# First-norm statistics in three early batches, and two tiles' probabilities turned in other PSUM banks

**Trace summary.** One profiled execution on the slowest core, in us unless ns is written; L12 is line 12 of the kernel. 1 busy time (PEld: TensorE's weight loads), 2 busy tenths in 40 slices (PEclk: granted clock), 3 DMA queues, 4 the chain that ended last, 5 costly groups with the idle time before them and its releaser, 6 DMA issues.

```text
span 147.4 us, 5066 instructions
## 1 busy us (share of the span) xinstructions
PE 135.8 (92%) x1800; PEld 115.4 (78%) x1800; DVE 120.9 (82%) x338; ACT 86.1 (58%) x262; POOL 97.7 (66%) x235
## 2 busy tenths in 40 slices
PE   7949899899999999999999999999999999997953
PEld 7939587589797978797888887888888886875733
DVE  4135578999999999999999999999999989977520
ACT  2317494949393929394857565765758493733510
POOL 1063846397778686868687787868596966467670
PEclk9999999999999999999999999999999999999999
DMA  4981011010201010010101010101000000000000
GB/s 114 310 350 40 7 33 39 1 42 2 60 0 49 9 46 8 18 36 18 36 16 37 0 53 0 53 0 53 0 18 0 18 0 22 0 24 0 18 18 18
DMA packets 5483, 5.77 MB, mean 39 GB/s; under 512 B 608, under 2 KB 4832, under 8 KB 5472
## 3 DMA queue, kind: packets, MB, share of 16 engines
q1 hardware_dynamic: 4896, 4.31, 9.9%
q10 hardware_dynamic: 576, 1.31, 2.6%
HBM read 4.57 MB, written 1.05 MB: 38 GB/s over the span
## 4 chain that ended last, share of the span: by engine, by line
DVE 56%; ACT 14%; issue 13%; POOL 5%; PE 5%; DMA 4%; DVEq 1%; ACTq 0%; POOLq 0%
DVE row_max L473 12%; DVE probs L480 11%; DVE rden L487 7%; ACT probs L307 5%; DVE sg L541 5%; DMA x_all<-x 4%; DVE hu L550 3%; DVE x_all L497 3%; ACT pT L311 2%; DVE x_all L555 2%; ACT hT L327 2%; DVE st L462 2%; DVE x2ln L514 2%; DVE x2l L519 2%; ACT th L319 2%
## 5 line engine op out<-in xcount | busy, mean ns | idle before, releaser
L307 ACT ACTIVATE probs<-probs,rstd 128x512 f32<-128x512 f32 x32 | 22.8, 717 | 16.8 <-DVE probs L480 16.8
L473 DVE TENSOR_REDUCE row_max<-ps_s 128x16 f32<-128x1024 f32 x16 | 19.5, 1216 | 5.4 <-PE ps_s L626 5.4
L228 POOL TENSOR_TENSOR hw<-hu,rw 128x384 f32<-128x384 f32 (+1 forms) x32 | 22.5, 724 | 1.3
L396 POOL TENSOR_TENSOR rstd<-ve,pows 128x1 f32<-128x1 f32 (+1 forms) x32 | 17.9, 558 | 5.4 <-POOL ve L392 3.1
L708 PE MATMUL ps_o<-we,hT 128*128 128x128 f32 x160 | 20.5, 275 | 0.2 <-ACT hT L327 0.2
L634 PE MATMUL ps_s<-cb,probs 128*128 128x128 f32 x128 | 20.0, 279 | 0.6
L480 DVE TENSOR_TENSOR probs<-ps_s,row_max 128x512 f32<-128x512 f32 x32 | 20.4, 680 | 0.1
L708 PEld LDWEIGHTS ps_o<-we,hT 128*128 128x128 f32 x160 | 19.2, 191 | 0.4 <-issue 0.4
L311 ACT COPY pT<-ps_s 128x512 f32<-128x512 f32 x32 | 19.2, 603 | 0.3 <-PE ps_s L634 0.2
L402 POOL TENSOR_TENSOR km<-kT,ca 128x512 f32<-128x512 f32 x16 | 16.7, 1042 | 2.6 <-ACT kT L284 2.6
L315 ACT CAST x2h<-ps_g 128x128 fp32r<-128x128 f32 x16 | 4.3, 266 | 24.1 <-PE ps_g L671 24.1
(11 more groups left out here) (70 smaller groups left out, 318.9 us busy)
## 6 DMA issues: line engine op xcount, KB each, us to landing
ctx<-ctx_x SPq DMA_DIRECT2D x14, 128.0 KB, 2.2
out<-x_all SPq DMA_DIRECT2D x16, 64.0 KB, 1.6
x_all<-x ACTq DMA_DIRECT2D x1, 768.0 KB, 9.6
we<-w_ffn SPq DMA_DIRECT2D x1, 576.0 KB, 9.5
we<-w_ffn SPq DMA_DIRECT2D x1, 388.0 KB, 6.5
ca<-consts_a SPq DMA_DIRECT2D x1, 258.0 KB, 3.4
ctx<-ctx_x ACTq DMA_DIRECT2D x2, 128.0 KB, 5.1
x_all<-x ACTq DMA_DIRECT2D x1, 256.0 KB, 5.6
```

Of the source, the lines that this page charges most:

```text
L228: eng.tensor_tensor(hw[:, part[f]].rearrange("p (e f) -> p e f", f=FE), hu[:, part[f]].rearrange("p (e f) -> p e f", f=FE), rw[:, e0:e1].r ...
L307: act.activation(half, half, ACT.Exp, scale=rstd1[:, bass.ds(t, 1)]).then_inc(probs_ready[c], 1)
L396: pool.tensor_tensor(rstd, ve, pows[:, 0:1], ALU.pow).then_inc(rstd_ready, 1)
L473: dve.tensor_reduce(row_max[:].rearrange("p (q h) -> p q h", h=4), ps_s[:, :, 0:4 * SEQ].rearrange("p q (h k) -> p q h k", k=SEQ), AX.X, A ...
```

**Starting point.**

| | before |
|---|---|
| median of three runs | 149.39 us (149.15 to 149.69) |
| profiled execution | 149.23 us, span 147.4 us |
| granted TensorE clock | 1.00 of full speed |
| PE busy | 135.8 us (92%) |
| DVE busy | 120.9 us (82%) |
| POOL busy | 97.7 us (66%) |
| ACT busy | 86.1 us (58%) |
| chain that ended last | DVE 56%, ACT 14%, issue 13%, POOL 5%, PE 5%, DMA 4% |
| DVE busy in 10 to 20 us, and in 40 to 50 us | 6.43 us, 9.67 us |

**Task.**

```python
# attention: 16 heads of 8, keys and values from ctx (32 x 64 x 128)
x = x + tanh(g_xattn) * (softmax(Q(layernorm(x)) @ K(ctx).T * 8**-0.5) @ V(ctx)) @ w_o.T
# experts: 8 of width 64, the best 2 of a row weighted by a softmax, and a shared one of width 128
h  = layernorm(x)
rw = top-2 softmax of (h @ Wr + bias), zero elsewhere
x  = x + tanh(g_ffn) * (sum_e rw_e * (silu(h @ Wg_e) * (h @ Wu_e)) @ Wd_e + (silu(h @ Sg) * (h @ Su)) @ Sd)
# layernorm(x) = (x - mean) / sqrt(var + 1e-5), no weights
```

**Patch.** Three things are changed together.

- The statistics of the first norm are made for several tiles in a row: tiles 0 to 3 in step -1, 4 to 9 in step 0, 10 to 15 in step 1. DVE does all `bn_stats` of a batch, then all `bn_aggr`, and POOL one addition and one power for the whole batch. From step 2 on no step holds any of them. The load of `x` is cut at the same tiles, and its second part goes out on SyncE's queue, ahead of the expert weights.
- The masked keys of tile 0 are made on DVE, ahead of the first batch, and no longer on POOL.
- The probabilities of tiles 0 and 1 are turned in `ps_g` and `ps_u`, which hold gate and up products from step 2 on. The scores of tile 1 are issued in step 0, ahead of tile 0's transposes, and wait for tile 0's shift (scores less row maximum) in place of the copies. The products of zeros that fill PE's idle time in step 0 are fewer, and go to `ps_o`.

```diff
--- before.py
+++ after.py
@@ -91,9 +91,9 @@
 
         x_all = sbuf("x_all", [P, n_tiles, P])
         ctx = sbuf("ctx", [P, 2, 2, P])
-        st1 = sbuf("st1", [P, 6])
-        mv1 = sbuf("mv1", [P, 2])
-        ve1 = sbuf("ve1", [P, 1])
+        st1 = sbuf("st1", [P, n_tiles, 6])
+        mv1 = sbuf("mv1", [P, n_tiles, 2])
+        ve1 = sbuf("ve1", [P, n_tiles])
         rstd1 = sbuf("rstd1", [P, n_tiles])
         qT = sbuf("qT", [P, 2, P])
         kT = sbuf("kT", [P, P])
@@ -139,7 +139,7 @@
         WQ = Y2
 
         consts_in, ffn_in = [sem("consts_a_in"), sem("consts_b_in")], [sem("ffn_in0"), sem("ffn_in1")]
-        x_in = [sem("x_in0"), sem("x_in1")]
+        x_in = [sem("x_in0"), sem("x_in1"), sem("x_in2")]
         ctx_in = [sem("ctx_in0"), sem("ctx_in1")]
         stored = sem("stored")
 
@@ -203,13 +203,19 @@
         u_cols = [slice(E_U0, E_U0 + F0 + EXPERTS), slice(E_U1, E_U1 + F1)]
         width = [F0, F1]
         chunks = [range(F0 // P), range(F0 // P, CHUNKS)]
-        loads = [slice(0, 4), slice(4, n_tiles)]
+        batches = [slice(0, 4), slice(4, 10), slice(10, n_tiles)]
         we_loads = [slice(0, E_G1), slice(E_G1, E_END)]
         we_split = [slice(0, E_G1), slice(E_G1, E_D)]
 
         s_banks = [ps_s[:, q, :] for q in range(QUADS)]
 
         X2T = ps_g[:, F0:F0 + P]
+        def pT_bank(k, c):
+            return (ps_g, ps_u)[c][:, :] if k in (0, 1) else s_banks[c]
 
         def hT_bank(f):
             return s_banks[2 + f][:, 0:len(chunks[f]) * P]
@@ -230,8 +236,14 @@
                               rw[:, e0:e1].rearrange("p (e o) -> p e o", o=1).broadcast_to([P, e1 - e0, FE]),
                               ALU.mult).then_inc(hw_ready[f], 1)
 
+        def masked_keys(eng, t, k):
+            eng.wait_ge(kT_ready, t + 1)
+            keys = kT[:].rearrange("p (b o k) -> p b o k", b=SEQS, o=1).broadcast_to([P, SEQS, 4, SEQ])
+            mask = head_mask.rearrange("p (o j u) -> p o j u", o=1, u=1).broadcast_to([P, SEQS, 4, SEQ])
+            eng.tensor_tensor(km[:, k % 2, :, :, :], keys, mask, ALU.mult).then_inc(km_ready, 1)
         def load_x(eng, i):
-            eng.dma_start(x_all[:, loads[i], :], x_tiles[:, loads[i], :]).then_inc(x_in[i], 16)
+            eng.dma_start(x_all[:, batches[i], :], x_tiles[:, batches[i], :]).then_inc(x_in[i], 16)
 
         def load_context(eng, t, k):
             if k >= 2:
@@ -247,6 +259,7 @@
 
             sp.dma_start(ca[:], consts_a).then_inc(consts_in[0], 16)
             sp.dma_start(cb[:], consts_b).then_inc(consts_in[1], 16)
+            load_x(sp, 1)
             for i, cols in enumerate(we_loads):
                 sp.dma_start(we[:, cols], w_ffn[:, cols]).then_inc(ffn_in[i], 16)
 
@@ -264,7 +277,7 @@
             load_context(act, 0, 0)
             load_x(act, 0)
             load_context(act, 1, 1)
-            load_x(act, 1)
+            load_x(act, 2)
             act.wait_ge(wq_centred, 1)
             act.activation(wq[:], WQ, ACT.Copy, scale=SCALE).then_inc(wq_ready, 1)
             act.wait_ge(vx_zeroed, 1)
@@ -299,16 +312,16 @@
 
             def exponentials(t, k, c):
                 if in_register(t):
-                    act.wait_ge(gates_ready, 1)
-                if c == 0:
-                    act.wait_ge(rstd1_ready, t + 1)
+                    act.wait_ge(rstd1_ready, len(batches))
+                elif c == 0:
+                    act.wait_ge(rstd1_ready, 1 + sum(k >= batch.start for batch in batches[1:]))
                 act.wait_ge(shifted[c], t + 1)
                 half = probs[:, k % 2, 8 * c:8 * c + 8, :]
                 act.activation(half, half, ACT.Exp, scale=rstd1[:, bass.ds(t, 1)]).then_inc(probs_ready[c], 1)
 
             def copy_probs(t, k, c):
                 act.wait_ge(pT_ready[c], t + 1)
-                act.copy(pT[:, 4 * c:4 * c + 4, :], s_banks[c].rearrange("p (c t) -> p c t", t=P)).then_inc(pT_copied[c], 1)
+                act.copy(pT[:, 4 * c:4 * c + 4, :], pT_bank(k, c).rearrange("p (c t) -> p c t", t=P)).then_inc(pT_copied[c], 1)
 
             def copy_second_norm(t, k):
                 act.wait_ge(x2T_ready, t + 1)
@@ -379,27 +392,24 @@
                 pool.wait_ge(we_hi_ready, i + 1)
                 pool.tensor_tensor(we_lo[:, cols], we[:, cols], we_hi[:, cols].bitcast(F32), ALU.subtract).then_inc(we_lo_ready, 1)
 
-            def first_inverse_root(t, k):
-                if k > 0:
-                    pool.wait_ge(rstd1_ready, t)
-                inverse_root(t, mv1, ve1[:], rstd1[:, bass.ds(t, 1)], mv1_ready, ve1_done, rstd1_ready)
+            def first_inverse_roots(i):
+                tiles = batches[i]
+                count = tiles.stop - tiles.start
+                pool.wait_ge(mv1_ready, i + 1)
+                pool.tensor_tensor(ve1[:, tiles], mv1[:, tiles, 1], pows[:, 2:3].broadcast_to([P, count]), ALU.add) \
+                    .then_inc(ve1_done, 1)
+                pool.wait_ge(ve1_done, i + 1)
+                pool.tensor_tensor(rstd1[:, tiles], ve1[:, tiles], pows[:, 0:1].broadcast_to([P, count]), ALU.pow) \
+                    .then_inc(rstd1_ready, 1)
 
             def second_inverse_root(t):
-                inverse_root(t, mv2, ve2[:], rstd2[:], mv2_ready, ve2_done, rstd2_ready)
-
-            def inverse_root(t, mv, ve, rstd, mv_ready, ve_done, rstd_ready):
-                pool.wait_ge(mv_ready, t + 1)
-                pool.tensor_tensor(ve, mv[:, 1:2], pows[:, 2:3], ALU.add).then_inc(ve_done, 1)
+                pool.wait_ge(mv2_ready, t + 1)
+                pool.tensor_tensor(ve2[:], mv2[:, 1:2], pows[:, 2:3], ALU.add).then_inc(ve2_done, 1)
                 if in_register(t):
                     pool.wait_ge(pows_ready, 1)
-                pool.wait_ge(ve_done, t + 1)
-                pool.tensor_tensor(rstd, ve, pows[:, 0:1], ALU.pow).then_inc(rstd_ready, 1)
-
-            def masked_keys(t, k):
-                pool.wait_ge(kT_ready, t + 1)
-                keys = kT[:].rearrange("p (b o k) -> p b o k", b=SEQS, o=1).broadcast_to([P, SEQS, 4, SEQ])
-                mask = head_mask.rearrange("p (o j u) -> p o j u", o=1, u=1).broadcast_to([P, SEQS, 4, SEQ])
-                pool.tensor_tensor(km[:, k % 2, :, :, :], keys, mask, ALU.mult).then_inc(km_ready, 1)
+                pool.wait_ge(ve2_done, t + 1)
+                pool.tensor_tensor(rstd2[:], ve2[:], pows[:, 0:1], ALU.pow).then_inc(rstd2_ready, 1)
 
             def top_share(t, k):
                 pool.wait_ge(e21_ready, t + 1)
@@ -431,16 +441,17 @@
             def step(s, k):
                 if exists(k - 3):
                     top_picks(s - 3, k - 3)
-                if exists(k + 1):
-                    first_inverse_root(s + 1, k + 1)
+                if k == -1:
+                    first_inverse_roots(0)
                 if exists(k - 3):
                     router_weights(s - 3, k - 3)
                     weigh(pool, s - 3, k - 3, 0)
                     weigh(pool, s - 3, k - 3, 1)
-                if exists(k + 1):
-                    masked_keys(s + 1, k + 1)
+                if exists(k + 1) and k >= 0:
+                    masked_keys(pool, s + 1, k + 1)
                 if k in (0, 1):
                     split_weights(k)
+                    first_inverse_roots(k + 1)
                 if exists(k - 2):
                     top_share(s - 2, k - 2)
                 if exists(k - 1):
@@ -453,20 +464,15 @@
             dve.memset(zeros[:], 0.0).then_inc(zeros_set, 1)
             dve.memset(vx[:], 0.0).then_inc(vx_zeroed, 1)
 
-            def first_stats(t, k):
-                for i, tiles in enumerate(loads):
-                    if k == tiles.start:
-                        dve.wait_ge(x_in[i], 16)
-                if not in_register(t) and k > 0:
-                    dve.wait_ge(mv1_ready, t)
-                dve.bn_stats(st1[:], tile_of(x_all, t)).then_inc(st1_done, 1)
-
-            def first_mean(t, k):
-                if not in_register(t):
-                    if k > 0:
-                        dve.wait_ge(ve1_done, t)
-                    dve.wait_ge(st1_done, t + 1)
-                dve.bn_aggr(mv1[:], st1[:]).then_inc(mv1_ready, 1)
+            def first_stats(i):
+                dve.wait_ge(x_in[i], 16)
+                for t in range(batches[i].start, batches[i].stop):
+                    stats = dve.bn_stats(st1[:, t, :], x_all[:, t, :])
+                stats.then_inc(st1_done, 1)
+                dve.wait_ge(st1_done, i + 1)
+                for t in range(batches[i].start, batches[i].stop):
+                    mean = dve.bn_aggr(mv1[:, t, :], st1[:, t, :])
+                mean.then_inc(mv1_ready, 1)
 
             def maximum(t, k):
                 dve.wait_ge(scores_ready, t + 1)
@@ -582,14 +588,14 @@
                     router_index(s - 2, k - 2)
                 if exists(k - 1):
                     second_mean(s - 1, k - 1)
-                if exists(k + 2):
-                    first_stats(s + 2, k + 2)
+                if k == -1:
```

(35 more changed lines are left out.)

**Forecast.** The prediction took DVE and ACT to bind the steady steps together. Steady steps gave -2.4 us and the late norm +1.0 us, summing to -1.4 us, so 148.0 us, range 145.9 to 149.5.

**Effect.** New time over old: 1.0181, so slower.

| | before | after |
|---|---|---|
| median of four runs | 149.29 us (149.15 to 149.69) | 151.78 us (151.73 to 152.93) |
| ratio, 95% interval | | 1.0181 (1.0129 to 1.0233) |
| profiled execution | 149.23 us, span 147.4 us | 151.78 us, span 150.0 us |
| granted TensorE clock, mean | 1.00 | 0.989 |
| chain that ended last, DVE / ACT / PE | 56% / 14% / 5% | 31% / 33% / 19% |

The kernel became slower by 1.8%. The prediction was 148.0 us.

The account below looks back on a forecast made before the run.

Parts of the forecast that it names:

- 2.8 - 0.9 - 0.4 us: Filling phase: the third batch delays tile 0's second norm by about 1.5 us at most, 1.0 us if operations overlap.
- the 0.9 us: Before tile 0's second norm: existing gap of 0.94 us after its aggregation, mostly waiting for POOL, subtracted from the delay.
- +1.0 us for the later norm: Filling phase: price of the third batch ahead of tile 0's second norm, which later steps don't win back.
- -2.4 us for the steady steps: Steps 2 to 13: about 0.2 us given back in each by removing DVE's statistics and aggregation.
- -1.4 us: Whole kernel: sum of -2.4 us in the steady steps and +1.0 us in the filling, giving 148.0 us.
- The half of the reasoning that held: Steady steps, DVE: statistics fill the wait for ACT's tanh; their 0.29 us turns idle, less some 0.03 us.
- The half that fell: Steady steps, DVE: the aggregation of 0.17 us, coming behind `sg`, is on the path.
- The price of the third batch on DVE: Ahead of tile 0's second norm: six times 0.29 + 0.17, about 2.8 us of DVE time.
- the prediction gave them 0.4 us: Filling phase: estimated gain by the first residual, since tile 0's values still wait for copies on ACT.
- The way to the other side: ACT's chain and PE's in-order scores hold the loop's period; late third batch costs 1.5 us: 150.9 us; slower had chance 0.11.

**Why the prediction was wrong.**

**The main cause: a batch root ahead of a root that was needed at once, on an engine that works in order.** The prediction let tile 0's second norm move by 2.8 - 0.9 - 0.4 us, 1.5 us at most and 1.0 us in the sum. The 2.8 us were the third batch on DVE; the 0.9 us, the way through POOL's root of that norm, it subtracted as hidden behind the batch. That is the failed step: this root could not run beside the batch. In the changed kernel the root of tiles 10 to 15, whose values nothing uses before tile 10 (the loop waits for all three roots once, from tile 4 on), stands in GpSimd's program ahead of it. It waits for DVE's batch, which ends at 22.39 us, and takes 0.20 and 1.32 us; only then come the 0.19 and 0.55 us that tile 0 needs, whose input had been ready at 20.70 us. DVE stood idle for 2.50 us in front of the second norm. With nothing but this order turned round (from here on: the reordered kernel), it took 149.52 us in place of 151.78 us, and the way from the start of tile 0's aggregation to that of its norm shrank from 4.37 to 1.79 us. At the same mean granted clock of 0.988 and 0.989 the two took 149.46 to 149.82 us and 151.73 to 151.79 us. Data alone, which input the norm needs and when it is ready, doesn't give the wait; what stands ahead in the queue of the engine that makes it does. The Trainium skill, "PSUM — Partial Sum Buffer", "Engine vs sequencer instructions", says that GpSimd's queue is strictly first in, first out; the trace agrees, with 3.33 us between the ready input at 20.70 us and the start of its root at 24.03 us.

**The sum, term by term.** The prediction had +1.0 us for the later norm and -2.4 us for the steady steps. From the two traces: tile 2's maximum, right behind that norm, starts 2.27 us later than before; the next step takes 0.57 us more, for which the prediction had no term; the 12 steps behind it take 0.29 us less. That is +2.55 us in place of -1.4 us. The missed gain in the loop, 2.1 us, is thus the largest error of the sum if the norm's delay is taken as one term. But that term holds two errors that offset each other: less the 2.50 us of DVE's wait for POOL the norm would have started at 22.39 us, 0.23 us earlier than before, where the prediction had it 1.0 us later. With the loop's error alone the sum would be +0.7 us. And that the kernel became slower is POOL's order: the reordered kernel, with the same small gain in the loop, is not slower than the one before (ratio 0.9974, 0.9931 to 1.0018).

**A cost that came on top: the clock.** The wait left TensorE idle for 2.82 us, and the granted clock fell to 0.50 of full speed (1.2 GHz) right behind it. The gate and up products of tile 0 took 0.52 us in place of 0.34 us, and the step from tile 2's to tile 3's maximum 7.58 us, where it takes 6.93 us with the order turned round and 6.91 us with the idle stretch filled by products of zeros. That is 0.65 us. The prediction has no term for the clock. It isn't the main cause: with the stretch filled and POOL's order left, the wait of 2.50 us stayed, and the kernel took 152.35 us. In the profiled execution of that kernel the clock fell elsewhere, at tile 0's transposes and in the last 11 us.

**The gain in the steady steps was mis-sized.** The prediction gave 0.2 us for each of 12 steps, 2.4 us in all: DVE's statistics of 0.29 us ahead of the wait for ACT's tanh would turn into idle time, the aggregation of 0.17 us behind it would be saved. Measured: 92.15 us before and 91.86 us after over these 12 steps, 0.29 us in all: each two steps in the loop took 15.33 us in place of 15.44 us, and 0.2 us were lost once, between the maxima of tiles 4 and 5. The half of the reasoning that held is that the statistics (0.29 us) only fill DVE's wait for ACT's tanh: put back alone on the reordered kernel, they leave two loop steps at 15.33 us. The half that fell is that the aggregation (0.17 us) behind the products is on the path in full: put back alone, it makes two steps 15.37 us, 0.04 us more. In the step that ends a loop turn it cost nothing: with and without it the chain has DVE's sequencer with the loop's branch in the same place, between the last product and the norm, which would explain it. In the other step it cost 0.04 us of its 0.17 us; the second norm's row starts 0.10 us behind its start. Another 0.07 us of two steps' 15.44 us belongs to neither alone; whether to both together or to the waits that went with them on ACT and POOL was not tried.

**The price of the third batch on DVE was overestimated.** The prediction took six times the time of one pair, 2.8 us. In a row, the six statistics took 1.23 us and the six aggregations 0.51 us, 1.77 us from the first start to the last end, since rows of one kind overlap. In the reordered kernel tile 2's maximum comes 9.46 us behind tile 1's in an execution at full clock, and 8.82 us behind in the change with its statistics tile by tile again: 0.64 us is what the batch itself costs there. Less the 0.27 us that it saves over the 12 later steps (92.12 us tile by tile, 91.85 us in the reordered kernel) and 0.11 us in the step before them, 0.26 us of loss are left in place of the intended gain. Runs at a clock of 1.000 say the same: 147.43 and 147.56 us tile by tile, 147.66 to 148.13 us in the reordered kernel.

**What did gain.** The masked keys of tile 0 on DVE, the turned probabilities in the free banks and the earlier scores of tile 1 work better than the prediction said: with the statistics tile by tile again, the kernel with these parts took 149.09 us (ratio to the kernel before 0.9944). Tile 0's first residual started at 19.73 us in it, and at 19.80 us in the change, in place of 20.79 us: 1.06 and 0.99 us earlier, where the prediction gave them 0.4 us. How the gain is shared between these parts was not tried. The better part is hidden in the median by the clock: six of ten executions at a mean clock of 0.988 took about 149.1 us, the two at 1.000 took 147.43 and 147.56 us.

**The way to the other side** was named with 150.9 us: no gain in the loop, and 1.5 us for the late norm. No gain in the loop was nearly right; the 1.5 us were too much for DVE's batch, and the wait on POOL was missing. That its time is near the measured 151.78 us is partly luck.

**What to carry to other kernels.**

When work is gathered into a batch and put early, follow every queue that it passes through, not just the first: here the batch's root also held up, on the second engine, an instruction whose own input was ready. Work that nothing needs soon belongs behind the operation on the path; here this was a swap of two calls. An engine that is 97% busy (DVE in 40 to 50 us of the kernel before, 9.67 of 10 us) is not thereby the bound: see what ends the idle time in front of its operations (here ACT's tanh), since what is taken away ahead of such a wait turns into idle time.

**What the runs showed of the hardware.**

- The granted clock fell in some executions and not in others of one and the same kernel. The kernel before took 148.85 to 149.40 us in 13 runs at 1.000 and 149.52 to 150.42 us in six at 0.984 to 0.989; the reordered kernel 147.66 to 148.13 us in four at 1.000 and 149.46 to 149.82 us in six at 0.988. In the recorded one of the latter the fall came behind 2.12 us without work on TensorE in step 0; with 2.02 us at the same place, in the reordered kernel with the statistics added in the loop, the clock stayed at 1.00. With seven more products of zeros there, two of ten executions still had a large fall. The Trainium skill, "TensorE: Matmul & The Clock Gate", "Part 1: The HAM clock gate", "What's actually happening", calls the point at which the clock goes up run-variable; these runs show the like of a fall.
- The groups differ in more than the clock. Their middles are 1.8 us apart, while the fall itself costs 0.84 us in the trace, in the step from tile 1's maximum to tile 2's; tile 1's maximum also starts later in it, at 13.38 us, where it is 12.58 to 12.69 us in three traces of variants of this kernel without a fall (on another chip of the same kind). Still, a time of such a kernel is to be compared together with its mean granted clock: by the ratio of all runs the reordered kernel can't be told from the one before (0.9974, 0.9931 to 1.0018), while the runs of both at 1.000 don't overlap.
- A power of six columns on GpSimd took 1.32 us, of four 1.05 us, and of one 0.55 us. So a batch of six costs less than six powers one by one (3.3 us), but holds the queue for longer at a stretch.
- The same bn_stats of 128 columns took 0.29 us in the loop and 1.23 us for six in a row, about 0.21 us each; the records of single ones are 0.26 to 0.29 us long in the row too, so that they overlap.
